# Feed-forward hand-overs by token block, other ScalarE orders and later weight loads in a layer of attention and feed-forward

**Profiler page.** The page is one execution under the profiler, slowest core; times in us unless marked ns, Lnnn a source line. Parts: engine busy times, 40 slices in busy tenths (PEclk is TensorE's granted clock), DMA queues, the critical chain, the costliest instruction groups (busy, mean ns, idle before and its releaser), DMA issues.

```text
span 1824.1 us, 30338 instructions; the slowest of 8 cores (1817.4 to 1824.1 us)
## 1 busy us (share of the span) xinstructions
PE 1592.5 (87%) x9900; PEld 787.6 (43%) x9900; DVE 1384.3 (76%) x2038; ACT 1095.2 (60%) x1628; POOL 119.6 (7%) x163
## 2 busy tenths in 40 slices
PE   3777886999977778888669999999999999999996
PEld 1444553444545443434324444444444444444442
DVE  4665667788758877776979889798897988988830
ACT  3774564778621233445767677776776768777641
POOL 1110000000010000000000110101102011020101
PEclk9999998999989999999969999999999999999999
DMA  9719554994284345547600650825708347074333
GB/s 191 181 49 211 187 201 118 224 232 139 97 160 128 111 149 178 183 161 135 92 0 1 95 74 20 114 36 85 84 1 122 46 76 92 1 110 59 43 51 46
DMA packets 61754, 195.25 MB, mean 107 GB/s; under 512 B 6656, under 2 KB 9120, under 8 KB 56224
## 3 DMA queue, kind: packets, MB, share of 16 engines
q0 software_dynamic: 27024, 69.21, 28.8%
q1 hardware_dynamic: 34576, 124.10, 21.8%
HBM read 168.11 MB, written 77.61 MB: 135 GB/s over the span
## 4 chain that ended last, share of the span: by engine, by line
PE 62%; DVE 18%; issue 11%; ACT 5%; DMA 3%; DVEq 1%; ACTq 0%; POOL 0%; SPq 0%; POOLq 0%
PE pp L942 22%; PE pp L891 16%; PE pp L542 5%; PE pp L815 4%; PE pp L731 3%; PE pp L789 3%; DVE rs L1360 2%; DVE rs L1354 2%; DMA wr<-Wv 2%; DVE rs L1398 1%; DMA rs<-x 1%; DVE rs L1376 1%; DVE wr L1202 1%; DVE wr L1206 1%; ACT rs L1698 1%
## 5 line engine op out<-in xcount | busy, mean ns | idle before, releaser
L942 PE MATMUL pp<-wr,ag 128*128 128x512 fp8e4 x2048 | 492.2, 385 | 19.4 <-ACT rs L1698 19.2
L891 PE MATMUL pp<-rs,wr 128*128 128x512 bf16 x2048 | 485.6, 382 | 21.6 <-DVE rs L1442 10.5
L942 PEld LDWEIGHTS pp<-wr,ag 128*128 128x128 bf16 x2048 | 201.9, 99 | 276.2 <-issue 48.1
L891 PEld LDWEIGHTS pp<-rs,wr 128*128 128x128 fp8e4 x2048 | 199.2, 98 | 262.1 <-issue 31.3
L1746 ACT ACTIVATE rs<-rs,cb_sb,cw_sb 128x512 f32<-128x512 f32 x256 | 194.7, 808 | 93.4 <-DVE rs L1376 93.3
L1376 DVE TENSOR_TENSOR rs<-pp,rs 128x1024 f32<-128x1024 f32 x128 | 156.9, 1225 | 82.3 <-PE pp L891 78.7
L1708 ACT ACTIVATE hx<-rs 128x512 f32<-128x512 f32 x256 | 160.0, 629 | 51.3 <-DVE rs L1360 47.7
L1684 ACT CAST ag<-rs 128x1024 bf16<-128x1024 int16 x128 | 133.1, 1047 | 86.6 <-DVE rs L1442 77.4
L1360 DVE SCALAR_TENSOR_TENSOR rs<-rs,cw_sb 128x512 f32<-128x512 f32 x256 | 180.6, 748 | 0.0
L1354 DVE SCALAR_TENSOR_TENSOR rs<-rs,cw_sb 128x512 f32<-128x512 f32 x256 | 180.1, 746 | 0.0
L1442 DVE TENSOR_TENSOR rs<-hx,pp 128x1024 int16<-128x1024 f32 x128 | 145.5, 1218 | 10.6 <-PE pp L924 10.6
(11 more groups left out here) (163 smaller groups left out, 1723.9 us busy)
## 6 DMA issues: line engine op xcount, KB each, us to landing
wr<-w1T SPq DMA_DIRECT2D x32, 1024.0 KB, 5.8
wr<-w2T SPq DMA_DIRECT2D x32, 1024.0 KB, 6.2
rs<-x SPq DMA_DIRECT2D x32, 512.0 KB, 7.0
out<-rs SPq DMA_DIRECT2D x32, 512.0 KB, 2.8
out<-x POOLq DMA_DIRECT2D x8, 2048.0 KB, 26.8
out<-bo POOLq DMA_DIRECT2D x8, 2048.0 KB, 28.6
out<-rs POOLq DMA_DIRECT2D x64, 256.0 KB, 9.5
xq_sp<-rs SPq DMA_DIRECT2D x32, 256.0 KB, 4.1
```

The lines of the kernel that those rows point to most:

```text
L891: ins = pe.matmul(pb[4 + 2 * (g % 2) + j], self.w1f[:, kc * DH + hc * 128: kc * DH + hc * 128 + 128], xq[:, kc], start=(kc == 0), stop=(kc ...
L942: ins = pe.matmul(self.pb[tb], self.h2q[:, hc * TT + tb * 128: hc * TT + tb * 128 + 128], self.w2f[:, hc * D + half * 512: hc * D + half * ...
```

**Starting point.**

- time before, median of 3 runs: 1830.16 us (1824.99 to 1834.04)
- profiled execution: its time, its span: 1825.66 us, 1824.1 us
- TensorE matmul busy (PE): 1592.5 us, 87%
- VectorE busy (DVE): 1384.3 us, 76%
- ScalarE busy (ACT): 1095.2 us, 60%
- GpSimd busy (POOL): 119.6 us, 7%
- chain that ended last, by engine: PE 62%, DVE 18%, issue 11%, ACT 5%, DMA 3%
- chain, largest lines: L942 (second product) 22%, L891 (first product) 16%, L542 (product with Wv) 5%

**Reference program.**

```python
xn = layernorm(x)                                   # x: 16 x 2048 x 1024
x = x + attn(xn, Wk, Wq, Wv, Wo, bo) + ffn(xn, w1, conv_w, conv_b, w2)

def attn(x, Wk, Wq, Wv, Wo, bo):                    # 16 heads of 64
    k, q, v = heads(x @ Wk), heads(x @ Wq) / 8, heads(x @ Wv)
    q_l, k_l = mean of q, of k over groups of 32 tokens      # 64 landmarks
    s1 = softmax(q @ k_l.T); s2 = softmax(q_l @ k_l.T); s3 = softmax(q_l @ k.T)
    out = s1 @ (pinv(s2, 6 iterations) @ (s3 @ v))
    return out @ Wo + bo

def ffn(x, w1, conv_w, conv_b, w2):                 # hidden 4096
    h = act_quant(x) @ ternary(w1).T                # int8 per token, ternary weights
    h = silu(conv over 3 neighbouring tokens, per channel (h) + conv_b)
    return act_quant(h) @ ternary(w2).T
```

**Patch.** Six things change. (1) In the prologue, ScalarE's iteration begins with the copy `act_z`, and `act_q` comes third; both stood last. (2) In the first softmax of sequence 1, `act_s1t` comes ahead of the first exp. (3) GpSimd issues the loads of WqT and Wo after VectorE has found the maxima of the second and the fourth pair of heads; before, both went out once the landmarks were made. (4) SyncE stores the inverse quantization scales of sequence 1 after three ternary loads; before, ahead of all of them. (5) In the feed-forward part, `act_out` of the first half is cut in two: blocks 0 and 1 are evicted one iteration earlier, blocks 2 and 3 where all four were; and the first 8 hidden chunks of the second half run block by block (`pe_second_lead`). (6) The last group's second product has its own function: its first half goes to banks 4 to 7, its second half runs block by block, and each block has its own semaphore count, on which its eviction waits.

```diff
@@ -34,6 +34,7 @@
 LAG = 3
 BF = ml_dtypes.bfloat16
 A_FROM, A_TO = 2, 30
+N_LEAD = 8
 NHP = NHC // 2
 N_ABS3 = 20
 N_DIR = 8
@@ -268,7 +269,7 @@
         at_st1
         wa_ld0 wa_ld1 wa_abs tot_ps wsc wt_ld0 wt_ld1 wt_dv wt_st0 wt_st1
         w2_ld xq_ld iv_ld h_ps sm_ps h_ev h_seam h_edge h_a1 h_a3
-        h_t1 h_si h_ab h_mx m_fin m_tp m_dg m_bc q_ti q_cv ya yb ev_a ev_b r_x r_b
+        h_t1 h_si h_ab h_mx m_fin m_tp m_dg m_bc q_ti q_cv ya yb yl ev_a ev_b r_x r_b
         o_st0 o_st1 o_st2 o_st3""".split()
         self.S = {n: self.nc.alloc_semaphore(name=n) for n in names}
 
@@ -320,11 +321,12 @@
         self.barrier(sp, "sp")
 
         sp.dma_start(out=self.blk, in_=self.blk_d).then_inc(S["blk"], 16)
-        self.sp_inv(sp, 1)
         for k in range(NPC):
             if k >= N_DIR:
                 self.sp_tern_store(sp, k)
             self.sp_tern_load(sp, k + 2)
+            if k == 2:
+                self.sp_inv(sp, 1)
         sp.wait_ge(S["blk"], 32)
         sp.wait_ge(S["inv_st"], 32)
         self.barrier(sp, "sp")
@@ -910,7 +912,9 @@
                     for k in a_slots(hc):
                         self.pe_second(pe, gt - 1, 0, k)
             for k in range(NHC):
-                if gt:
+                if gt and k == 0:
+                    self.pe_second_lead(pe, gt - 1)
+                elif gt and k >= N_LEAD:
                     self.pe_second(pe, gt - 1, 1, k)
                 if k == 11:
                     pe.wait_ge(S["m_fin"], gt + 1)
@@ -923,9 +927,45 @@
                     pe.wait_ge(S["m_dg"], gt + 1)
                     pe.matmul(pb[7], self.ones, self.macc, start=True, stop=True
                               ).then_inc(S["m_bc"], 1)
-        for half in range(2):
-            for k in range(NHC):
-                self.pe_second(pe, NG - 1, half, k)
+        self.pe_second_last(pe)
+
+    def pe_out(self, pe, bank, half, hc, tb):
+
+        return pe.matmul(self.pb[bank],
+                         self.h2q[:, hc * TT + tb * 128:hc * TT + tb * 128 + 128],
+                         self.w2f[:, hc * D + half * 512:
+                                  hc * D + half * 512 + 512],
+                         start=(hc == 0), stop=(hc == NHC - 1))
+
+    def pe_second_lead(self, pe, gt):
+
+        for tb in range(NTB):
+            pe.wait_ge(self.S["ev_a"], gt * NTB + tb + 1)
+            for hc in range(N_LEAD):
+                ins = self.pe_out(pe, tb, 1, hc, tb)
+                if tb == NTB - 1:
+                    ins.then_inc(self.S["yb"], 1)
+
+    def pe_second_last(self, pe):
+
+
+        S = self.S
+        pe.wait_ge(S["h_ev"], NG * NHP)
+        for hc in range(NHC):
+            pe.wait_ge(S["q_cv"], (NG - 1) * NHP + hc // 2 + 1)
+            for tb in range(NTB - 1):
+                ins = self.pe_out(pe, 4 + tb, 0, hc, tb)
+                if hc == NHC - 1:
+                    ins.then_inc(S["yl"], 1)
+        pe.wait_ge(S["q_ti"], NG * NHP)
+        for hc in range(NHC):
+            ins = self.pe_out(pe, 7, 0, hc, NTB - 1)
+        ins.then_inc(S["yl"], 1)
+        for tb in range(NTB):
+            pe.wait_ge(S["ev_b"], (NG - 2) * NTB + tb + 1)
+            for hc in range(NHC):
+                ins = self.pe_out(pe, tb, 1, hc, tb)
+            ins.then_inc(S["yl"], 1)
 
     def pe_second(self, pe, gt, half, hc):
         S = self.S
@@ -935,16 +975,9 @@
                 pe.wait_ge(S["w2_ld"], 32)
                 pe.wait_ge(S["h_seam"], NHP)
         for tb in range(NTB):
-            if hc == 0 and half:
-                pe.wait_ge(S["ev_a"], gt * NTB + tb + 1)
-            elif hc == 0 and gt:
+            if hc == 0 and gt:
                 pe.wait_ge(S["ev_b"], (gt - 1) * NTB + tb + 1)
-            ins = pe.matmul(self.pb[tb],
-                            self.h2q[:, hc * TT + tb * 128:
-                                     hc * TT + tb * 128 + 128],
-                            self.w2f[:, hc * D + half * 512:
-                                     hc * D + half * 512 + 512],
-                            start=(hc == 0), stop=(hc == NHC - 1))
+            ins = self.pe_out(pe, tb, half, hc, tb)
         ins.then_inc(S["yb" if half else "ya"], 1)
 
 
@@ -1451,12 +1484,12 @@
         S = self.S
         ac.wait_ge(S["ones"], 1)
         for b in range(1, NB + LAG):
+            self.act_z(ac, 0, b - 1)
             self.act_ex(ac, 0, b - 2)
+            self.act_q(ac, 0, b - 1)
             self.act_v(ac, 0, b - LAG, 0)
             self.act_eq(ac, 0, b - 2)
             self.act_v(ac, 0, b - LAG, 1)
-            self.act_z(ac, 0, b - 1)
-            self.act_q(ac, 0, b - 1)
         ac.wait_ge(S["const"], 64)
         self.barrier(ac, "act")
         for s in range(NSEQ):
@@ -1638,11 +1671,10 @@
     def act_first(self, ac, s):
         if s:
             for i in range(NB + 1):
-                if i < NB:
-                    self.act_exp1(ac, s, i, 0)
                 if i:
                     self.act_s1t(ac, s, i - 1)
                 if i < NB:
+                    self.act_exp1(ac, s, i, 0)
                     self.act_exp1(ac, s, i, 1)
                 if i:
                     self.act_attn(ac, s, i - 1)
@@ -1672,9 +1704,11 @@
             self.act_centre(ac, gt, 0)
             for p in range(NHP):
                 if gt and p == A_TO // 2 - 1:
-                    self.act_out(ac, gt - 1, 0)
+                    self.act_out(ac, gt - 1, 0, (2, 3))
                 if p + 1 < NHP:
                     self.act_centre(ac, gt, p + 1)
+                if gt and p == A_TO // 2 - 2:
+                    self.act_out(ac, gt - 1, 0, (0, 1))
                 self.act_silu(ac, gt, p)
             for p in range(NHP):
                 g = gt * NHP + p
@@ -1684,18 +1718,23 @@
                 ac.copy(self.h2q[:, p * 1024:(p + 1) * 1024], self.qa[p % 4]
                         ).then_inc(S["q_cv"], 1)
                 if gt and p == NHP - 3:
-                    self.act_out(ac, gt - 1, 1)
-        self.act_out(ac, NG - 1, 0)
-        self.act_out(ac, NG - 1, 1)
-
-    def act_out(self, ac, gt, half):
-        S = self.S
-        ac.wait_ge(S["yb" if half else "ya"], NHC * (gt + 1))
+                    self.act_out(ac, gt - 1, 1, range(NTB))
+        self.act_out(ac, NG - 1, 0, range(NTB))
+        self.act_out(ac, NG - 1, 1, range(NTB))
+
+    def act_out(self, ac, gt, half, blocks):
+        S = self.S
         n = 2 * gt + half
-        for tb in range(NTB):
+        for tb in blocks:
+            bank = tb
+            if gt == NG - 1:
+                ac.wait_ge(S["yl"], half * NTB + tb + 1)
+                bank = tb if half else 4 + tb
+            else:
+                ac.wait_ge(S["yb" if half else "ya"], NHC * (gt + 1))
             if n:
                 ac.wait_ge(S["o_st%d" % tb], 16 * n)
-            ac.activation(self.xa[tb], self.pb[tb], AF.Copy,
+            ac.activation(self.xa[tb], self.pb[bank], AF.Copy,
                           scale=self.sc2[gt % 2][:, tb:tb + 1]
                           ).then_inc(S["ev_b" if half else "ev_a"], 1)
 
@@ -1765,7 +1804,9 @@
             for t in (self.qlbd, self.klbd, self.ztbd):
                 gp.memset(t, 0.0).then_inc(S["bdz"], 1)
             gp.wait_ge(S["kl_ps"], s + 1)
+            gp.wait_ge(S["l3_nm"], s * NPAIR + 2)
             self.gp_weight(gp, "WqT", self.slot[1], "w_qt")
+            gp.wait_ge(S["l3_nm"], s * NPAIR + 4)
             self.gp_weight(gp, "Wo", self.slot[0], "w_o")
             self.barrier(gp, "gp")
             if s == 0:
```

**After the run.** Run time went down by 2.3%.

The changed kernel takes 1785.3 us (median of 4 runs, 1784.05 to 1789.7). Its ratio to the kernel before is 0.9767, 95% interval 0.9752 to 0.9782: 2.3% faster. The profiled execution took 1784.05 us, its span is 1782.4 us. Some executions of these kernels ran with the cores of a die at a lower clock and took 4 to 12% longer; the medians in this text leave them out.

The account below looks back on a forecast made before the run. The prediction took hand-overs between engines, not one engine's work, as the bound. Its terms of 12, 10, 7, 8 and 10 us summed to 47 us, cut to 42 for what VectorE and ScalarE take back: 1788 us, range 1766 to 1812.

Parts of the forecast that it names:

- Boundaries between groups: Feed-forward group boundaries: split evictions and block-wise lead free 8 of 14 us of TensorE's eviction waits over seven boundaries.
- The end: End of the kernel: other banks remove 7.4 us of standstills, earlier evictions save about 2.5 us; together 10 us.
- Prologue: Prologue: act_z first saves 12 us, half of TensorE's 24.6 us of waits, since act_q can then wait for VectorE.
- First softmax of sequence 1: First softmax of sequence 1: act_s1t first saves 10 us of TensorE's 16.3 us of waits in 15 blocks.
- Ternary weights: Ternary weight loads: SyncE no longer stands at the scales' store and attention weights leave later; 7 us.
- The later loads: Attention weights leaving later: counted within the 7 us for ternary weights, with late arrival feared only in the slower outcome.
- The slower outcome that the prediction feared: ScalarE blocks on act_q and early evictions, 1.5 us each over 16 blocks and 7 groups, weights late; 1845 us; slower: 0.04.

**Why the prediction was right, and which of its terms were wrong.**

The forecast was 1788 us, within 1766 to 1812, against 1785.3 measured. It added up five gains, most of them some half of a wait read from the trace, to 47 us and took off 5 us for what VectorE and ScalarE would take back. The direction and the total were right; of the five terms two held, three were mis-sized, and one loss was missing. The errors cancelled, so that the total came out this near is in part luck.

**The main cause is the feed-forward hand-overs.** With the feed-forward part alone put back the kernel took 1816.21 us, and that part 996.5 instead of 967.9 us: 28.6 of the 40.6 us by which the median core got shorter. The prediction gave it 18 of its 47 us. The other stages together gave 12 us net, since the later loads took back most of the prologue's gain.

- *Boundaries between groups, forecast 8 us, measured 16.0.* The forecast took the waits that the trace named (some 2 us of a group's 116.1) and let half of them go. Its missing piece is the clock. In the kernel before, a boundary with its wait for evictions (1.5 us, then three single matmuls with waits of 0.2 us behind each) was followed by about 3.4 us at the lower clock. TensorE's second product (L942) at one boundary before (start us, us, engine line, in brackets the wait and what ended it):

```profile
1368.07 0.38 PE L942 MATMUL pp<-wr,ag 128*128 128x512 fp8e4 x1 [1.53 <-ACT rs L1698]
...
1369.80 11.46 PE L942 MATMUL pp<-wr,ag 128*128 128x512 fp8e4 x45 [0.20 <-ACT rs L1698]
```

  Stretches of this boundary, and of one after (start:end, us, busy us and number of instructions of PE, PEld, DVE, ACT, POOL, then PEclk, the granted share of TensorE's full clock, DMA share, GB/s):

```profile
1360.00:1369.60 9.60, 7.66 (x34) 3.03 (x31) 9.26 (x12) 8.22 (x14) 1.06 (x2) 1.00 0.07 13
1369.60:1373.00 3.40, 3.20 (x8) 1.17 (x9) 3.40 (x5) 3.31 (x7) 3.40 (x4) 0.51 0.92 274
1373.00:1382.00 9.00, 9.00 (x45) 4.32 (x44) 4.84 (x8) 2.75 (x5) 0.14 (x1) 1.00 1.03 111
```

```profile
1344.00:1349.60 5.60, 5.60 (x28) 2.54 (x27) 5.43 (x7) 4.78 (x9) 1.75 (x2) 1.00 0.16 7
1349.60:1353.00 3.40, 3.40 (x18) 1.51 (x17) 3.40 (x6) 3.40 (x8) 2.19 (x3) 1.00 0.98 188
1353.00:1362.00 9.00, 7.65 (x38) 3.61 (x37) 7.46 (x12) 3.86 (x6) 0.62 (x1) 1.00 0.97 130
```

  Granted 0.51 of the full clock is the level of 1.2 GHz: 8 matmuls in 3.4 us, where 18 run at 2.4 GHz. Before, every core had such a stretch at five to seven of its boundaries; after, no core has one between the first group and the end. What it costs shows where the same program ran with and without it: in the kernel before, a core took 114.80 us for a group without the fall and 116.1 to 116.5 for those with it; the changed kernel with the block-wise start of the second half (the lead) alone taken out took 114.13 us without and 115.83 with, on different cores. So of the 2.5 us by which a steady group got shorter (116.1 to 113.57) the clock is at least 1.3 (116.1 to 114.80; up to 1.7 where the two cases stand in one run), the split evictions alone some 0.7 (114.80 to 114.13), the lead 0.56 (114.13 to 113.57).
- *The end, forecast 10 us, measured 13.4.* The two standstills were priced at 7.4 us, and the last 324 matmuls, now without a gap, take 7.65 us less (77.74 to 70.09). The size was right, the reason only in part: TensorE stood 4.9 us there (3.28, 0.98 and three times 0.2), and another 1.6 us or so is the clock, which fell behind the first standstill: the 127 matmuls that followed took 29.19 us, while 125 behind the second took 27.15. For the time behind the last matmul 2.5 us were forecast, by ScalarE's evictions alone; it fell by 5.7 us, from 12.7 (1811.4 to 1824.1) to 7.0 (1775.4 to 1782.4), as three of the four stores also left earlier. The Trainium skill, Perfetto Trace Analysis, section "Optimizing Tensor Performance", says that independent matmul groups should rotate through PSUM banks so that the evacuation of one overlaps the next one's matmuls; the trace agrees, since the last group's first half, moved to banks that the evictions don't use, starts with no gap where TensorE stood for 3.28 us.

**Prologue, forecast 12 us, measured 11.9: right, but the half was a guess.** The forecast took half of TensorE's 24.6 us of waits for the copy `act_z`, since the copy `act_q`, moved up too, can wait for VectorE. Putting `act_z` first took TensorE's waits for it from 38.4 to 15.4 us; of these 23 us, 11.8 came back as waits for the copy `act_eq`, which now stands behind `act_q`. At `act_q` ScalarE waits less than before (9.5 to 11.7 us on the eight cores, 16.3 to 16.7 before), so it is not shown that VectorE took the half back. With the old order alone put back the prologue took 135.1 instead of 122.6 us and the kernel 1797.64 us.

**First softmax of sequence 1, forecast 10 us, measured 8.1: right.** Putting the copy `act_s1t` ahead of the exp took TensorE's wait for it from 16.3 to 1.4 us, and its waits for VectorE's softmax rose by 4.2.

**Ternary weights, forecast 7 us, measured 1.7.** VectorE's wait for w2T did go, from 8.2 to 0.8 us, but it was VectorE's, and the forecast took it for the stage's. An 8 us wait of VectorE was worth under 3 us of the stage (170.9 to 168.3 us with the later loads alone put back). Our reading, not tested: in that stage TensorE, VectorE and ScalarE hand work round for the iterated inverse, and VectorE's work on ternary weights has room beside it. The chain's line for w2T, 13.56 us before, was read as support; after, the chain still shows 12.34 us of such a load beside a wait of 0.8 us in all. A DMA in the chain is listed with its whole transfer, not with what anyone waited.

**The later loads, forecast harmless, cost 10 us.** This is the step that failed. The prediction counted the later loads of WqT and Wo as part of the 7 us gained and feared only that they might arrive late; they did not, no wait of TensorE in any core's trace ends with them. In sequence 0, SyncE streams pieces of w1T in the same stage, and ScalarE sums each one between the exps that free TensorE's banks. Moved from the stage's start into its middle, the two loads slow those pieces: the chain of every core then holds two w1T loads of 9 to 11 us, where before it held none, and the stage takes 161.3 instead of 151.8 us. With the two loads alone put back it took 151.1 us, TensorE's wait for those exps fell from 11.8 to 3.4 us, and the kernel took 1773.55 us (0.9707 of the kernel before): the changed kernel is better without this part. In sequence 1 it brought nothing either: 169.2 us with later loads, 168.3 without. That the stage is long because the shorter prologue left more bytes to it is ruled out by both runs: with the old prologue and the later loads the stage took 163.5 us. The Trainium skill, DMA: Bandwidth & Descriptors, section "Issuing engines are not separate DMA queues", states that transfers started by sync and gpsimd run on the same 16 DMA engines and interleave. The trace agrees: in the changed kernel the w1T pieces of 1 MB issued beside WqT's load took 10.4 us to land, those beside Wo's 12.3 us, and those issued between the two loads 5.7 us.

**The slower outcome that the prediction feared did not come.** It was to be ScalarE blocking at `act_q` in the prologue and on early evictions, 1.5 us in each of 16 blocks and 7 groups, with late weights on top, at 1845 us. These 23 times 1.5 us make 34.5 us and lead from the forecast of 1788 us to 1822; the rest had no number behind it.

**What to carry to other kernels.**

Price a removed wait by what its engine does next: a VectorE wait of 8 us was worth under 3, while a TensorE wait of 2 us a group was worth 2.5, for it took a fall of the clock with it; so read the granted clock right behind each repeated gap. A load that is moved later is not free where another engine streams pieces through the same DMA engines: look for who waits for these pieces in the new place. A total that is right can hide terms that are wrong by 8 to 10 us each way, so compare stage by stage.

**What was not expected of the hardware.**

TensorE's granted clock fell to 1.2 GHz for about 3.4 us behind waits of 1.5 us and three of 0.2 us with single matmuls between them; it was not expected that so short a gap is followed by a fall. The wait does not decide it alone: in the kernel before, the slowest core had the same waits at its first two boundaries and kept 2.4 GHz there; in the changed kernel with the lead alone taken out, seven cores waited 1.6 and 0.2 us at each boundary and kept 2.4 GHz, while the eighth, with the same waits, fell in four boundaries running. What separates them no run here shows.
